# Attention: the rotated dimensions of a head pair in three full 128-row query tiles, rotary partners exchanged between partitions by DMA

### What is the reference?

```python
B, S, L = (2, 128, 128)          # here 4 batches of 256 rows
DIM_Q, H, K, D_C, D_CQ, R = (256, 16, 128, 64, 192, 64)
def _rotate_half(x):
    half = x.shape[-1] // 2
    return jnp.concatenate([-x[..., half:], x[..., :half]], axis=-1)
def _apply_rope(x, sin, cos):
    return x * cos + _rotate_half(x) * sin
...
q_hk = (hidden_q @ Wq.T).reshape(Bv, Sv, H, K)
q_big = jnp.einsum('bshk,hkq->bshq', q_hk, w_kc_q)
q_big = _apply_rope(q_big, sin_q[None, :, None, :], cos_q[None, :, None, :])
kv_r = _apply_rope(kv_c, sin_k[None], cos_k[None])
q_r = jnp.einsum('bshq,hqr->bhsr', q_big, W_qr)
k_r = jnp.einsum('bld,hdr->bhlr', kv_r, W_kr)
scores = jnp.einsum('bhsr,bhlr->bhsl', q_r, k_r)
attn = jax.nn.softmax(scores, axis=-1)
ctx_c = jnp.einsum('bhsl,bld->bhsd', attn, kv_r)
ctx_lat = jnp.einsum('bhsd,hkd->bhsk', ctx_c, w_kc_kv)
ctx = ctx_lat.transpose(0, 2, 1, 3).reshape(Bv, Sv, H * K)
return ctx @ Wo.T
```

### Which lines change?

The 192 rotated dimensions of the two heads of a pair (384) are laid in three tiles of 128 rows in place of four of 96: tile 0 and tile 1 hold dimensions 0 to 63 and 96 to 159 of head 0 and head 1, and tile 2 holds the 32 + 32 that are left of each head. So there are six query tiles of a pair (three for each half of the rows of x) in place of eight. The partner of a dimension now lies in another partition of the same tile: VectorE writes the sine product to TS, DMAs exchange blocks of 64 (tile 2: 32) partitions of it into RO, and GpSimd adds the cosine product. Queries are computed in steps 0, 1, 3, 4, 5 and 7, and the second `to_context` of a pair moves from step 1 to step 2. The sign goes into the sine table, the weights and tables are loaded in the new order of dimensions by more and smaller DMAs, and the queue issues exchanges and loads in one unrolled sequence.

```diff
+CUT = 64
+REST = HALF - CUT
+QT = 3
...
     elif f == 2:
-        for h in range(2):
-            pe.transpose(o[:, h * HALF:(h + 1) * HALF], g.WQR[u][:, h, :, :].rearrange("j a r -> j (a r)"),
-                         g.ident[0:HALF, 0:HALF])
-        mm = pe.transpose(o[:, 2 * HALF:2 * HALF + DC], g.WKR[u][:, :, :].rearrange("d h r -> d (h r)"),
+        for at, w, cols in ((0, 0, 2 * CUT), (2 * CUT, 1, 2 * REST)):
+            pe.transpose(o[:, at:at + cols], g.WQR[u][0:cols, w, :, :].rearrange("q h r -> q (h r)"),
+                         g.ident[0:cols, 0:cols])
+        mm = pe.transpose(o[:, DQ:DQ + DC], g.WKR[u][:, :, :].rearrange("d h r -> d (h r)"),
                           g.ident[0:DC, 0:DC])
...
     elif f == 4:
         for h in range(2):
-            for a in range(2):
-                mm = pe.matmul(o[0:HALF, (2 * h + a) * DC:(2 * h + a + 1) * DC],
-                               g.RT[:, a, h * HALF:(h + 1) * HALF], g.RT[:, h, 2 * HALF:2 * HALF + DC],
-                               start=True, stop=True)
+            pe.matmul(o[:, DC * h:DC * h + DC], g.RT[:, h, 0:2 * CUT], g.RT[:, h, DQ:DQ + DC],
+                      start=True, stop=True)
+        for h in range(2):
+            mm = pe.matmul(o[DC * h:DC * h + DC, 2 * DC:3 * DC], g.RT[:, h, 2 * CUT:DQ], g.RT[:, h, DQ:DQ + DC],
+                           start=True, stop=True)
...
-DW = 7 * 16
+LOADS = 4
+DW = 12 * 16
+ROPE_LOADS = 12 * 16
+
+
+def load_part(sp, g, i, r, u, part):
+
+    two_heads = bass.ds(2 * r, 2)
+    if part == 0:
+        sp.dma_start(g.WQ[u][:, :, :], i["L1_xattn_Wq"].rearrange("(h k) n -> k h n", k=HK)[:, two_heads, :]
+                     ).then_inc(g.d_w[u], 16)
+    elif part == 1:
+        wcq_v = i["L1_xattn_w_kc_q"].rearrange("h k (a j) -> k h a j", a=2)
+        for h in range(2):
+            main, rest = (0, 2 * CUT) if h == 0 else (2 * REST, 0)
+            sp.dma_start(g.WCQ[u][:, h, main:main + 2 * CUT].rearrange("p (a j) -> p a j", a=2),
+                         wcq_v[:, bass.ds(2 * r + h, 1), :, 0:CUT]).then_inc(g.d_w[u], 16)
+            sp.dma_start(g.WCQ[u][:, h, rest:rest + 2 * REST].rearrange("p (a j) -> p a j", a=2),
+                         wcq_v[:, bass.ds(2 * r + h, 1), :, CUT:HALF]).then_inc(g.d_w[u], 16)
+    elif part == 2:
+        wqr_v = i["L1_xattn_W_qr"].rearrange("h q r -> q h r")
+        sp.dma_start(g.WCV[u][:, :, :], i["L1_xattn_w_kc_kv"].rearrange("h k d -> k h d")[:, two_heads, :]
+                     ).then_inc(g.d_w[u], 16)
+        for a in range(2):
+            sp.dma_start(g.WQR[u][a * CUT:(a + 1) * CUT, 0, :, :], wqr_v[a * HALF:a * HALF + CUT, two_heads, :]
+                         ).then_inc(g.d_w[u], 16)
+            sp.dma_start(g.WQR[u][a * REST:(a + 1) * REST, 1, :, :],
+                         wqr_v[a * HALF + CUT:(a + 1) * HALF, two_heads, :]).then_inc(g.d_w[u], 16)
+        sp.dma_start(g.WKR[u][:, :, :], i["L1_xattn_W_kr"].rearrange("h d r -> d h r")[:, two_heads, :]
+                     ).then_inc(g.d_w[u], 16)
+    else:
+        sp.dma_start(g.WO[u][:, :, :], i["L1_xattn_Wo"].rearrange("(c p) n -> p c n", p=P)[
+            :, :, bass.ds(2 * HK * r, 2 * HK)]).then_inc(g.d_w[u], 16)
 
 
 def load_pair(sp, g, i, r, u):
 
-    two_heads = bass.ds(2 * r, 2)
-    wqr_v = i["L1_xattn_W_qr"].rearrange("h (a j) r -> j h a r", a=2)
-    sp.dma_start(g.WQ[u][:, :, :], i["L1_xattn_Wq"].rearrange("(h k) n -> k h n", k=HK)[:, two_heads, :]
-                 ).then_inc(g.d_w[u], 16)
-    sp.dma_start(g.WCQ[u][:, :, :], i["L1_xattn_w_kc_q"].rearrange("h k q -> k h q")[:, two_heads, :]
-                 ).then_inc(g.d_w[u], 16)
-    sp.dma_start(g.WCV[u][:, :, :], i["L1_xattn_w_kc_kv"].rearrange("h k d -> k h d")[:, two_heads, :]
-                 ).then_inc(g.d_w[u], 16)
-    for h in range(2):
-        sp.dma_start(g.WQR[u][:, h, :, :], wqr_v[:, bass.ds(2 * r + h, 1), :, :]).then_inc(g.d_w[u], 16)
-    sp.dma_start(g.WKR[u][:, :, :], i["L1_xattn_W_kr"].rearrange("h d r -> d h r")[:, two_heads, :]
-                 ).then_inc(g.d_w[u], 16)
-    sp.dma_start(g.WO[u][:, :, :], i["L1_xattn_Wo"].rearrange("(c p) n -> p c n", p=P)[
-        :, :, bass.ds(2 * HK * r, 2 * HK)]).then_inc(g.d_w[u], 16)
+    for part in range(LOADS):
+        load_part(sp, g, i, r, u, part)
 
 
 def stage_first_layer(nc, g, i):
...
-                sp.dma_start(g.cosq[:, :, :], i["cosq"]).then_inc(g.d_ropeq, 16)
-                sp.dma_start(g.sinq[:, :, :], i["sinq"]).then_inc(g.d_ropeq, 16)
+                for table, name, first in ((g.cosq, "cosq", 0), (g.sinq, "sinq", 1)):
+                    for half, a in ((0, first), (1, 1 - first)):
+                        for rows, kind, j in ((CUT * half, 0, slice(0, CUT)), (REST * half, 1, slice(CUT, HALF)),
+                                              (2 * REST + REST * half, 1, slice(CUT, HALF))):
+                            w = CUT if kind == 0 else REST
+                            sp.dma_start(table[rows:rows + w, kind, :], i[name][j, a, :]).then_inc(g.d_ropeq, 16)
...
+                act.wait_ge(g.d_ropeq, ROPE_LOADS)
+                for rows, kind in ((slice(CUT, P), 0), (slice(REST, 2 * REST), 1), (slice(3 * REST, P), 1)):
+                    act.activation(g.sinq[rows, kind, :], g.sinq[rows, kind, :], ACT.Copy, scale=-1.0)
...
-        TM = two("TM", [HALF, 4, 512])
-        RO = sb("RO", [HALF, 2, 2, 2, 512])
+        TC = [sb(f"TC{x}", [P, 512]) for x in range(QT)]
+        TS = [sb(f"TS{x}", [P, 512]) for x in range(QT)]
+        RO = sb("RO", [P, 2, QT, 512])
 
 
...
-        FIRST, AHEAD = 5, 6
+        AHEAD, SECOND = 6, 2
+        GROUPS_Q = 2 * QT
+        ASKED = {0: 0, 1: 1, 3: 2, 4: 3, 5: 4, 7: 5}
+        SUMMED = {1: 0, 2: 1, 4: 2, 5: 3, 6: 4}
...
+        swap_ok = [sem(f"swap_ok{x}") for x in range(QT)]
+        SWAPS = (2 * 16, 2 * 16, 4 * 16)
+
...
             def _(sp):
-                with sp.Fori(0, PAIRS // 2 - 2, 1) as it:
-                    for u in range(2):
-                        r = it * 2 + (4 + u)
-                        sp.wait_ge(fold_ps, it * 12 + (DONE + 6 * (u + 1)))
-                        load_pair(sp, g, i, r, u)
+                def swapped(q, k):
+
+                    n, x = k // QT, k % QT
+                    w = CUT if x < 2 else REST
+                    sp.wait_ge(sin_ok, GROUPS_Q * q + (k + 1))
+                    sp.wait_ge(qc_ps, 2 * q + (n - 1 + QCPS0))
+                    for at in range(0, P, 2 * w):
+                        sp.dma_start(RO[at:at + w, n, x, :], TS[x][at + w:at + 2 * w, :]).then_inc(swap_ok[x], 16)
+                        sp.dma_start(RO[at + w:at + 2 * w, n, x, :], TS[x][at:at + w, :]).then_inc(swap_ok[x], 16)
+
+                for q in range(PAIRS):
+                    r, loads = q + 2, 2 <= q < PAIRS - 2
+                    for k in range(GROUPS_Q):
+                        swapped(q, k)
+                        if loads and k == 1:
+                            sp.wait_ge(fold_ps, FOLDS * (q + 1))
+                        if loads and 1 <= k <= LOADS:
+                            load_part(sp, g, i, r, r % 2, k - 1)
 
...
-                def queries(q, u, t):
-
-                    n, h, a = t // 4, t // 2 % 2, t % 2
-                    pe.wait_ge(rope_ok, 8 * q + (t - 1 + ROPE0))
+                def queries(q, u, k):
+
+                    n, x = k // QT, (0, 2, 1)[k % QT]
+                    pe.wait_ge(rope_ok, GROUPS_Q * q + (k - 1 + ROPE0))
                     pe.wait_ge(fold_ok, 6 * q + (2 + FOLD0))
-                    for k in range(KT):
+                    for c in range(KT):
                         for m, (cx, xx) in enumerate(split(g.CH[u], g.CL[u], g.XH, g.XL)):
-                            mm = pe.matmul(g.ps[0:HALF, QA + a, :],
-                                           cx[:, k, h * DQ + a * HALF:h * DQ + (a + 1) * HALF],
-                                           xx[:, k, 512 * n:512 * n + 512], start=(k == 0 and m == 0),
-                                           stop=(k == KT - 1 and m == 2))
+                            mm = pe.matmul(g.ps[:, QA + k % 2, :], cx[:, c, x * P:(x + 1) * P],
+                                           xx[:, c, 512 * n:512 * n + 512], start=(c == 0 and m == 0),
+                                           stop=(c == KT - 1 and m == 2))
                     mm.then_inc(q_ps, 1)
 
                 def to_context(q, u, n):
 
-                    pe.wait_ge(sum_ok, 8 * q + (4 * n + 4 + SUM0))
+                    pe.wait_ge(sum_ok, GROUPS_Q * q + (QT * n + QT + SUM0))
                     pe.wait_ge(fold_ok, 6 * q + (5 + FOLD0))
                     pe.wait_ge(qc_ok, 2 * q + (n + QC0))
-                    for a in range(2):
-                        for h in range(2):
-                            mm = pe.matmul(g.ps[DC * h:DC * h + DC, QP, :], g.M[u][:, 2 * h + a, :],
-                                           RO[:, n, h, a, :], start=(a == 0), stop=(a == 1))
+                    for h in range(2):
```

(107 more changed lines are left out.)

### What does the profiler show before the change?

How to read it: one execution, slowest core, us unless ns; L and a number is a source line. 1 busy time by engine, 2 the same in 40 slices (tenths; PEclk the granted TensorE clock), 3 DMA queues, 4 the chain that set the end, 5 groups by cost and what they waited for, 6 DMA issues and landing times. The chain is left out here.

```text
span 520.2 us, 9452 instructions
## 1 busy us (share of the span) xinstructions
PE 486.3 (93%) x3202; PEld 342.6 (66%) x3202; DVE 322.1 (62%) x881; ACT 245.3 (47%) x596; POOL 182.0 (35%) x181
## 2 busy tenths in 40 slices
PE   4998989989579999999999999999979999999997
PEld 2676878776235666565655656565767656999986
DVE  3988899741467766687767667776447684322202
ACT  3674354743026656666665766666653400332200
POOL 4051311303057467556656666566330000000000
PEclk9997999999799999999999999999999899999999
DMA  8813000000000020200102000000019400098002
GB/s 264 229 60 103 3 1 1 1 0 2 0 1 1 2 72 0 72 1 19 52 0 71 0 0 0 0 1 0 1 31 308 120 1 1 11 266 241 2 0 82
DMA packets 41298, 26.25 MB, mean 50 GB/s; under 512 B 10048, under 2 KB 40816, under 8 KB 41264
## 3 DMA queue, kind: packets, MB, share of 16 engines
q1 hardware_dynamic: 41264, 25.81, 17.2%
HBM read 24.75 MB, written 1.05 MB: 50 GB/s over the span
## 5 line engine op out<-in xcount | busy, mean ns | idle before, releaser
L1055 POOL TENSOR_TENSOR PB<-PB,inv 128x512 f32<-128x512 f32 x64 | 66.4, 1039 | 89.9 <-DVE inv L1117 89.3
L990 ACT ACTIVATE PB<-ps,low 128x256 f32<-128x256 f32 x128 | 59.5, 470 | 48.0 <-DVE low L1111 48.0
L1111 DVE TENSOR_REDUCE low<-ps 128x2 f32<-128x512 f32 x64 | 43.8, 685 | 31.7 <-PE ps L904 30.9
L1082 DVE TENSOR_TENSOR TM<-ps,cosq 96x512 f32<-96x512 f32 x64 | 43.9, 685 | 22.4 <-PE ps L882 21.0
L882 PE MATMUL ps<-XH,CH 128*96 128x512 f16 x128 | 49.7, 388 | 2.8 <-POOLq L1042 2.6
L882 PE MATMUL ps<-XL,CH 128*96 128x512 f16 x128 | 49.5, 387 | 0.0
L882 PE MATMUL ps<-XH,CL 128*96 128x512 f16 x128 | 49.3, 385 | 0.0
L1049 POOL TENSOR_TENSOR RO<-TM 96x512 f32<-96x512 f32 x32 | 40.5, 1265 | 20.8 <-DVE TM L1083 20.8
L1083 DVE TENSOR_TENSOR TM<-ps,sinq 96x512 f32<-96x512 f32 x64 | 43.3, 677 | 0.0
L358 POOL TENSOR_TENSOR HT<-GL,MS 128x512 f32<-128x512 f32 x16 | 20.3, 1277 | 63.2 <-ACT MS L630 48.2
L912 PE MATMUL ps<-ident,PB 128*128 128x128 f32 x256 | 40.6, 281 | 1.8 <-POOL PB L1055 1.1
(11 more groups left out here) (220 smaller groups left out, 967.6 us busy)
## 6 DMA issues: line engine op xcount, KB each, us to landing
EG<-in_L_ffn_W_gate_dram SPq DMA_DIRECT2D x10, 384.0 KB, 4.3
EU<-in_L_ffn_W_up_dram SPq DMA_DIRECT2D x10, 384.0 KB, 5.2
ED<-in_L_ffn_W_down_dram SPq DMA_DIRECT2D x10, 384.0 KB, 5.7
w<-in_L_ffn_W_dram SPq DMA_DIRECT2D x2, 1024.0 KB, 8.3
WQ<-in_L_xattn_Wq_dram SPq DMA_DIRECT2D x8, 256.0 KB, 2.8
WO<-in_L_xattn_Wo_dram SPq DMA_DIRECT2D x8, 256.0 KB, 3.0
WCQ<-in_L_xattn_w_kc_q_dram SPq DMA_DIRECT2D x8, 192.0 KB, 2.8
X<-in_x_dram SPq DMA_DIRECT2D x2, 512.0 KB, 4.2
```

Of the source, the lines that this page charges most:

```text
L990: e = act.activation(PB[t % 2][:, h, :], g.ps[:, SC + t % 2, h * S:(h + 1) * S], ACT.Exp, bias=low[:, t % 2, h:h + 1], scale=-1.0, accum_o ...
L1055: pool.tensor_tensor(PB[t % 2][:, :, :], PB[t % 2][:, :, :], inv[:, t % 2, :].unsqueeze(2).broadcast_to([P, 2, S]), ALU.mult).then_inc(nor ...
L1082: dve.tensor_tensor(batches(TM[st % 2][:, c, :]), src, over(g.cosq[:, a, :]), ALU.mult)
L1111: dve.tensor_reduce(low[:, t % 2, :], g.ps[:, SC + t % 2, :].rearrange("p (h s) -> p h s", h=2), AX.X, ALU.min).then_inc(low_ok, 1)
```

### How fast was the old version?

| | |
|---|---|
| time, median of 3 runs | 522.74 us (521.63 to 523.2) |
| profiled execution, its own time | 521.89 us |
| its span in the profile | 520.2 us |
| TensorE busy | 486.3 us (93%) |
| VectorE / ScalarE / GpSimd busy | 322.1 / 245.3 / 182.0 us |
| query matmuls, 3 groups of 128 | 49.7 + 49.5 + 49.3 us |
| cosine and sine products, 64 each | 43.9 + 43.3 us |
| additions of `rotated`, 32 each | 40.5 + 40.5 us |
| turn into the context space, 128 records | 31.0 us |

### Faster or slower?

Change in run time: -2.8%.

The changed kernel took 508.46 us (median of 4 runs, 507.4 to 509.06), beside 522.97 us for the kernel before on the same chip (521.63 to 524.21): ratio 0.9721, 95% interval 0.9691 to 0.9751. The forecast was 508 us.

A forecast was written before the change was run, and what follows sets the result against it. TensorE was taken to set the pace in the attention stage. The sum was 522.7 - 18.1 (spared query matmuls) + 1 (late exchanges) + 2.5 (start) = 508.1 us; predicted 508 us, range 503 to 515 us.

The forecast's parts named there:

- The main cause: Attention loop: two query tiles fewer spare TensorE 12 x 0.216 = 2.6 us a pair, 18.1 us over seven pairs.
- the other engines' savings: Attention stage: the other engines have idle time, so only what TensorE is spared counts; no gain was counted for them.
- the turn into the context space: On TensorE in each pair: claimed to keep its eight records and its 1.9 us, so no change was counted.
- The price of the start: Kernel start: ten more table loads and five more loads for each of two pairs delay TensorE; 2.5 us stays.
- The exchange: Sine product, DMAs and GpSimd addition, off TensorE's path: about 4.4 us for four issues and a landing, placed a step later.
- late ones: Exchanges in the attention loop that land late: 1 us given back in all.
- the stretch ahead of the loop: First pair's queries, ahead of the loop: the first sum now waits for an exchange; nothing was counted.

### Why was the prediction right, and where its terms were off?

**The main cause.** The change is faster because TensorE sets the pace of the attention loop and was spared twelve matmuls of 512 columns a pair, which start 0.216 us apart whether their weights have 96 columns or 128. With only those matmuls put back into the changed kernel it took 527.7 us, and a pair 30.42 us in place of 27.83, 12 x 0.216 more. With ten of them taken from the kernel before and all else left, a pair went from 29.93 to 27.78 us and the kernel from 523.3 to 508.8 us. This step was predicted, and holds.

**What the other engines' savings gave.** Next to nothing, as predicted. In the five middle pairs of the kernel before, TensorE waited twice for a normalised tile of GpSimd, 0.6 us in all; in the changed kernel never. That is about 0.1 us a pair.

**The step that failed: the turn into the context space was taken to keep its time.** The turn is the product of the rotated queries with M, two calls a pair of eight records each. The prediction read 1.9 us for a call, which is the busy time of the overlapping records (1.94); from start to start it was 1.77 us, and what counts is that it didn't stay so. It keeps its eight records, but they now come in two forms of weights, 128 x 64 and 64 x 64, and each change of form costs about 0.15 us. The call took 2.02 us from its start to the transposes behind it; with the last four records computed on 128 rows against zeros it took 1.87 us and the pair 27.53 us in place of 27.83. So the change inside the two calls costs 0.30 us a pair.

Another 0.30 us comes from where the second call stands, and is read from the lengths of the steps (a pair runs in eight steps, 0 to 7). Before, the call stood in step 1 directly ahead of the products with the latent context, which have 64 columns as well, so no change of form lay between them. Now it stands in step 2 between scores and transposes of 128 columns. Step 1 lost 1.72 us with the call (5.05 to 3.33 us), which is eight starts of 0.216 us and nothing else. Step 2 lost 1.30 us of queries and still got 0.87 us longer (2.17 to 3.04 us), so there the call costs 2.17 us: the same 1.72 and three changes of form, into 64 columns, inside the call, and out again. The first call, which stood alone before too, costs 0.16 us more in step 6. Together that is 0.6 us a pair against the 2.6 us of the matmuls; with the 0.1 us of waits, a pair gained 2.1 us, and not 2.6. The Trainium skill, TensorEngine Tiling (Array Packing), Key Properties, says that "Mode switching requires drain"; the trace agrees, with 0.15 us from 128 rows to 64 at 64 columns.

The seven pairs gave 13.6 us where the sum had 18.1. Of the 4.5 us that are missing, 2.5 are in the five middle pairs and 0.4 in the last of the seven. The other 1.7 us are in the first pair, which gained only 0.9 us. At full clock it would have gained 1.5 (29.16 us with the twelve matmuls put back, less 2.59, beside 28.08 before): TensorE, with less to do, then waits 0.84 us there for GpSimd's first normalised tile (seen with the matmuls put back and with the third tile on 128 rows). In the changed kernel's profile that wait was covered by a stretch at the lower clock, which made the pair 0.6 us longer still.

**The price of the start was too high.** The prediction gave back 2.5 us for ten more table loads and ten more weight loads. In the profiles of the two kernels the attention's first query matmul came 0.36 us later. That figure alone says little, as the first query came at 135.89 and 137.15 us in two kernels with the old loads and between 134.45 and 138.80 us in four with the new ones. Much of this is the clock: between 20 and 60 us it was granted at its lower level for a part that cost TensorE from 1.8 us (first query at 134.45; granted clock 0.92 from 20 to 42 us) to 5.1 us (at 138.35; 0.99, then 0.73 from 42 to 60 us). With that taken off, the new loads cost between 0.3 and 1.6 us, whichever of the two is set against whichever of the four; this is an estimate from such windows.

Two things ate the rest. The twelve table loads took 6.4 us to issue where two had taken 1.0, but two of the loads behind them had taken 1.98 and 1.69 us to issue before, and now took 0.47 and 0.48, so the first weights were issued at 18.26 us in place of 15.59. Why those two became quick is not shown. And the second fold (the product of a pair's weights ahead of its use), 1.1 us late, lost a wait of its own: TensorE's idle time for ScalarE in it fell from 2.37 to 1.58 us. Another idle time of 0.8 us appeared in the first fold, where ScalarE, which now also turns the sign of the sine table (1.26 us), began its part 0.9 us later. The step that missed is that issue time was carried straight to TensorE.

**The exchange.** It was predicted to be hidden, with 1 us given back for late ones. In the loop it costs nothing: without the exchange a pair takes the same 27.83 us. GpSimd waited 11.9 us in eight exchanges of the middle pairs, the longest 3.1 us, and no wait of TensorE came of it, since the transposes of a tile come a step later. Ahead of the loop it isn't hidden. TensorE was through with the first pair's queries at 147.3 us and waited 1.79 us for the first sum, until 149.05; without the exchange it did not wait there, and the kernel took 506.0 us, 2.5 less. In the profiles 1.9 us lie between the first query and the turn; the rest isn't told apart from the scatter of the start. With the wait ahead of the first scores, TensorE's waits in this stretch grew from 2.6 to 4.6 us, and the twelve query matmuls that were spared covered it: the scores started 17.7 us after the first query in place of 18.1. The prediction counted nothing for that stretch, which was nearly so. The Trainium skill, DMA: Bandwidth & Descriptors, Anatomy of one DMA — SWDGE (gpsimd) path, gives a fixed cost of about 2.0 us for a DMA issued by GpSimd; the exchanges, issued by SyncE, landed 2.0 us (64 KB) and 2.3 us (128 KB) after issue, near that figure.

**That the sum was right to 0.5 us is luck: its errors cancel.** In the profiles the loop was overrated by 4.5 us. The start and the late exchanges were overcharged by 3.1 us, and the stretch ahead of the loop gave 0.45 us that wasn't counted. The last stage, whose instructions did not change, was 1.3 us shorter in the profiled execution because no stretch at a lower clock fell in it: it took 133.6 us in each of the four profiled kernels without such a stretch, 134.8 in the kernel before (0.91 of full clock over 20 us) and 135.2 with the matmuls put back (0.88 over 14.6 us).

### What carries over to other kernels?

Where TensorE follows one instruction with the next, price a change by the starts of its matmuls, not by their busy time (0.216 us and not 0.388 here): packing tiles of 96 columns of weights into 128 was worth the starts of the matmuls it removed, 2.6 us a pair. Then count the changes of form of the weights: moving a 64-column group away from another one, and splitting it into two row counts, took back 0.6 of these 2.6 us. The partner exchange by DMA was free where its consumer came a step later and its late arrivals stayed on an engine with room (a pair took 27.83 us with and without it), and cost TensorE a wait of 1.8 us in the pair that is worked ahead of the loop.

### What was not expected of the hardware?

A change of the form of the weights has a price that no wait shows: 0.15 us when 64 rows follow 128, in a stretch where TensorE counts as 100% busy. Two more such changes, from 128 columns into 64 and back, cost 0.30 us together (2.17 us for the call, less 1.72 for its starts and 0.15 for the change inside).

The float16 weight loads of 128 columns are shorter than those of 96: 98 ns against 123. Weight loads of the kernel before, between 190 and 330 us (busy, mean ns), and of the changed one behind it:

```profile
L882 PEld LDWEIGHTS ps<-XH,CH 128*96 128x96 f16 x76 | 9.3, 123 | 4.0
```

```profile
L932 PEld LDWEIGHTS ps<-XH,CH 128*128 128x128 f16 x61 | 6.0, 98 | 3.9
```

Here both hide behind matmuls that start 0.216 us apart, so the shorter load gains nothing. The Trainium skill, TensorE: Matmul & The Clock Gate, Weight-path perf modes — Fast Weight Load (FWL) and DoubleRow, has fast weight load on at 128 weights of a type other than float32; the two rows agree.

TensorE's clock fell to its lower level (1.2 GHz) in the changed kernel at 155.2 us, in the middle of a run of query matmuls whose starts went from 0.216 to 0.426 us, and came back at 158.6 us. Before it, TensorE had been idle for 2.8 us, until 153.9 us. In the kernel before such a stretch lay between 400 and 420 us, in the one without the exchange between 150 and 154 us (0.72 on average from 148 to 154 us), and with the matmuls put back there was none from 154 to 162 us (1.00), after the same wait of 2.8 us. With the matmuls put back it lay in the last stage instead (0.88 from 391.4 to 406 us). Each is 1.7 to 1.8 us of full clock, and made the part of the kernel that it fell in 0.6 us longer where it covered a wait and 1.3 to 1.6 us where it didn't. In these profiles it moved from kernel to kernel, which is more than what some of the experiments were to tell apart; the length of a middle pair in the timeline was free of it.
